# Summing three vector pairs on VectorE before TensorE contracts them, and moving one scalar pair to GpSimd

## The diff under test

One letter of the division of scalar duos turns from D to P, and GpSimd gets a fifth buffer. VectorE's first three vector duos (three components, same weights) are added into the first one's buffer; TensorE contracts only this sum, and raises the counter of summed duos by three. The places of the vector duos in TensorE's step are set anew.

```diff
-    SS, VV = "PPPPDDDDDDDDDDDD", "DDDDPPPPPPPP"
+    SS, VV = "PPPPPDDDDDDDDDDD", "DDDDPPPPPPPP"
-    NB = {"D": 6, "P": 4}
+    NB = {"D": 6, "P": 5}
-    VV_AT = {0: (0, 1), 1: (2,), 2: (3, 4), 3: (5,), 4: (6, 7), 5: (8,), 6: (9, 10), 7: (11,)}
+    VV_AT = {0: (0, 3), 2: (4, 5), 3: (6,), 4: (7, 8), 5: (9,), 6: (10,), 7: (11,)}
+    FOLDED = 3
+                def fold(c, b):
+                    first, second, third = (duo["D"][(NS["D"] + k) % NB["D"]] for k in range(FOLDED))
+                    dve.wait_ge(made_d, c * len(OF["D"]) + NS["D"] + FOLDED)
+                    nc.vector.tensor_tensor(first[:, :, :], first[:, :, :], second[:, :, :], ALU.add).then_inc(folded, 1)
+                    dve.wait_ge(folded, 2 * c + 1)
+                    nc.vector.tensor_tensor(first[:, :, :], first[:, :, :], third[:, :, :], ALU.add).then_inc(folded, 1)
                             if VV[q] == "D":
                                 pairs_vector(*c, q)
+                        fold(*c)
-                    pe.wait_ge(made[e], c * len(OF[e]) + OF[e].index(q) + 1)
+                    if q == len(SS):
+                        pe.wait_ge(folded, 2 * c + 2)
+                    else:
+                        pe.wait_ge(made[e], c * len(OF[e]) + OF[e].index(q) + 1)
-                    ins.then_inc(duo_summed, 1)
+                    ins.then_inc(duo_summed, FOLDED if q == len(SS) else 1)
```

More of the change, by code:

```diff
@@ L640, in stage_edges0 @@
          p2_made, msg_made, made_d, made_p, duo_summed, y_made, y_used, y_summed, u_copied, r_copied, same_made, added,
-         zeroed, agg_cleared, stored, scalar_spread, vector_spread, rest_spread) = (
+         zeroed, agg_cleared, stored, scalar_spread, vector_spread, rest_spread, folded) = (
             sem("e0_" + n) for n in (
@@ L645, in stage_edges0 @@
                 "u_copied", "r_copied", "same_made", "added", "zeroed", "agg_cleared", "stored",
-                "scalar_spread", "vector_spread", "rest_spread"))
+                "scalar_spread", "vector_spread", "rest_spread", "folded"))
         made = {"D": made_d, "P": made_p}
```

## The program it belongs to

```python
u0 = einsum('nu,nv,uvw->nw', xs, a0, Wu_ss) * INV64 \
   + einsum('nui,nvi,uvw->nw', xv, a1, Wu_vv) * (INV_SQRT3 * INV32)
u1 = einsum('nu,nvi,uvw->nwi', xs, a1, Wu_sv) * INV_SQRT2048 \
   + einsum('nui,nv,uvw->nwi', xv, a0, Wu_vs) * INV_SQRT2048
```

## Where the time went without the edit

| what | before |
|---|---|
| time, median of 3 | 4972.98 us (4964.15 to 4978.13) |
| profiled execution, its time / span | 4964.39 / 4962.6 us |
| TensorE busy, whole span | 4487.9 us (90%) |
| VectorE busy | 3704.4 us (75%) |
| GpSimd busy | 3690.7 us (74%) |
| contraction of VectorE's duos, L1037 | 789.5 us, 3200 records (four to a duo) |
| contraction of GpSimd's duos, L1037 | 592.6 us, 2400 records |
| VectorE scalar duos, L890 | 600 of 1202 ns |
| GpSimd scalar duos, L825 | 200 of 2905 ns |
| GpSimd vector duos, L834 | 400 of 3061 ns |

### Profiler output for the unedited kernel

How to read it: one execution, slowest core, us unless ns; L and a number is a source line. 1 busy time by engine, 2 the same in 40 slices (tenths; PEclk the granted TensorE clock), 3 DMA queues, 4 the chain that set the end, 5 groups by cost and what they waited for, 6 DMA issues and landing times. The chain is left out here.

```text
span 4962.6 us, 77270 instructions
## 1 busy us (share of the span) xinstructions
PE 4487.9 (90%) x23237; PEld 2122.9 (43%) x23237; DVE 3704.4 (75%) x6065; ACT 1522.2 (31%) x3266; POOL 3690.7 (74%) x2051
## 2 busy tenths in 40 slices
PE   4888699999999999999999999999577777778999
PEld 2666233333333333333333233332376667765665
DVE  3888588888888888888888888888444444437886
ACT  4555111111111111111111111110366666635775
POOL 1223688888888888888888888886577777764666
PEclk9888799999999999999999999999777777778999
DMA  6887777777777777777777777776233333337885
GB/s 190 290 289 249 192 191 196 187 194 198 192 200 197 200 200 190 192 191 192 198 194 198 194 198 200 194 191 170 46 62 62 61 62 62 62 35 302 310 309 220
DMA packets 621652, 901.00 MB, mean 182 GB/s; under 512 B 211382, under 2 KB 564897, under 8 KB 621566
## 3 DMA queue, kind: packets, MB, share of 16 engines
q1 hardware_dynamic: 403663, 813.16, 56.5%
q0 software_dynamic: 214400, 85.00, 11.6%
q10 hardware_dynamic: 3503, 1.79, 0.2%
HBM read 656.85 MB, written 241.31 MB: 181 GB/s over the span
## 5 line engine op out<-in xcount | busy, mean ns | idle before, releaser
L834 POOL TENSOR_TENSOR e_duoP<-e_x_v,e_a_v 128x1000 f32<-128x1000 f32 x400 | 1067.7, 3061 | 20.1 <-PE e_ps_u L1037 20.1
L927 DVE TENSOR_TENSOR e_prod<-e_ps_y,e_a_v 128x1500 f32<-128x1500 f32 x400 | 687.3, 1718 | 266.2 <-PE e_ps_r L1094 261.8
L1037 PE MATMUL e_ps_u<-e_duoD,t_w_pair 128*64 128x500 f32 x3200 | 789.5, 599 | 0.0
L890 DVE TENSOR_TENSOR e_duoD<-e_x_s,e_a_s 128x1000 f32<-128x1000 f32 x600 | 679.9, 1202 | 11.0 <-DMA e_a_s<-a_s 9.5
L927 DVE TENSOR_TENSOR e_prod<-e_ps_y,e_x_v 128x1500 f32<-128x1500 f32 x400 | 683.4, 1709 | 0.0
L1037 PE MATMUL e_ps_u<-e_duoP,t_w_pair 128*64 128x500 f32 x2400 | 592.6, 600 | 17.5 <-POOL e_duoP L825 17.5
L849 POOL DMA_INDIRECT x<-e_total,e_put x200 | 415.2, 2076 | 258.8 <-issue 162.1
L825 POOL TENSOR_TENSOR e_duoP<-e_x_s,e_a_s 128x1000 f32<-128x1000 f32 x200 | 497.5, 2905 | 21.0 <-DMA e_a_s<-a_s 17.2
L981 ACT COPY e_sums<-e_ps_u 128x500 f32<-128x500 f32 x50 | 28.8, 576 | 1348.3 <-PE e_ps_u L1037 1348.3
L815 POOL DMA_INDIRECT e_rows<-h,e_ends x200 | 364.9, 1824 | 96.4 <-issue 69.4
L1083 PE MATMUL e_ps_y<-e_sT,t_w_vec 64*128 64x500 f32 x1600 | 431.0, 626 | 3.8 <-DVE e_prod L927 3.8
(11 more groups left out here) (201 smaller groups left out, 8181.4 us busy)
## 6 DMA issues: line engine op xcount, KB each, us to landing
e_a_v<-a_v SPq DMA_DIRECT2D x600, 250.0 KB, 5.1
e_a_s<-a_s SPq DMA_DIRECT2D x400, 250.0 KB
e_x_v<-x_v SPq DMA_DIRECT2D x300, 250.0 KB, 6.0
e_x_s<-x_s SPq DMA_DIRECT2D x200, 250.0 KB
n_pre<-agg SPq DMA_DIRECT2D x49, 768.0 KB, 6.6
n_odd<-agg_odd SPq DMA_DIRECT2D x49, 768.0 KB, 7.6
agg<-e_zero SPq DMA_DIRECT2D x200, 187.5 KB
agg_odd<-e_zero SPq DMA_DIRECT2D x200, 187.5 KB
```

Source lines behind the costliest of these rows:

```text
L834: nc.gpsimd.tensor_tensor(out[:, :, :], bcast(x_v[:, i, k, :], 1, 2), a_v[:, i, 2 * m:2 * m + 2, :], ALU.mult).then_inc(made_p, 1)
L890: nc.vector.tensor_tensor(out[:, :, :], bcast(x_s[:, k, :], 1, 2), a_s[:, 2 * m:2 * m + 2, :], ALU.mult).then_inc(made_d, 1)
L927: nc.vector.tensor_tensor(prod[y % 3][:, :, :], bcast(w, 1, 3), by, ALU.mult).then_inc(y_used, 1)
L1037: ins = nc.tensor.matmul(ps_u[half, 0:GE], T["w_pair"][:, first + n, :], x[:, n, :], start=(q == 0), stop=(q == len(BOTH) - 1))
```

## Timing with the edit

The kernel now needs 2.8% more time.

| | before | after |
|---|---|---|
| time, median | 4969.6 us (4964.15 to 4978.13, 4 runs) | 5110.87 us (5081.06 to 5125.58, 4 runs) |
| profiled execution, span | 4962.6 us | 5079.1 us |

The change makes the kernel slower: ratio 1.0281, 95% interval 1.0254 to 1.0309, 141 us by the medians. The profiled execution was the fastest of the four and shows 116.5 us of it, or 2.3 us for each of the 50 steps.

The account below looks back on a forecast made before the run. GpSimd was to become the limit: a 61.0 us cycle, 1.9 us above today's step (97 us in all), less 0.7 us of landing waits, left 1.2 us a step, 60 us; predicted 5035 us, range 4900 to 5085.

Parts of the forecast that it names:

- TensorE saves about 1.8 us a step: First edge stage: the fold takes two of 28 pairs off TensorE, about 1.8 us a step; alone worth 90 us.
- VectorE takes 1.2 us more and, having 86 us of 600 idle, makes at most a small wait: Ahead of VectorE's weighing: two additions less one product, net 1.2 us a step, mostly absorbed by idle time.
- GpSimd's own round of 61.0 us, 60.2 with shorter landing waits, sets the step: GpSimd's gather-to-gather cycle plus the fifth product makes 61.0 us, 1.9 above today's step; GpSimd becomes the limit.
- The 58.49 us that it started from: GpSimd's cycle before the change, first gather to first gather, taken to hold no wait for TensorE.
- the 2.5 of the forecast: Fifth scalar product on GpSimd: adds 2.5 us behind the last scatter, where it covers no landing waits.
- Landing waits shrink by 0.7 us a step: GpSimd's scatter waits shrink some 0.7 us when meeting other traffic, leaving 1.2 us a step, 60 us.
- The other side, that slack absorbs the product and 90 us are saved: Rival: GpSimd's waits are slack; fifth buffer and shorter step absorb the product, 4885 us; faster was given 0.2.

## Afterwards

### Why the prediction was wrong

The forecast had the direction, slower, and the part that causes it, GpSimd's fifth product. It said 60 us and at most 112; 141 us came. In what follows VectorE's block is its work from the compare (`e_same`) over its products and, after the change, the fold's two additions, up to the first weighing (`e_prod`); the weighing stretch is the rest of a step.

- **TensorE saves about 1.8 us a step: right.** The weighing stretch, which TensorE paces, went from 36.2 to 34.4 us in the steps shown. The saving never reached the end, since VectorE's block grew by more: TensorE waits 1.7 us a step for the first weighing behind the block, and 0.6 us for the next.
- **VectorE takes 1.2 us more and, having 86 us of 600 idle, makes at most a small wait: this step failed.** The 1.2 us was right as work (2.4 us for the additions, 1.1 us off for a product), but the idle time lies in the weighing stretch, where VectorE waits for TensorE. The block has next to none, and it grew from 22.8 to 27.4 us in two steps compared, from 23.0 to 26.9 us on average over 1200 to 3200 us: beside the work, some 3 us more of standing still behind GpSimd. The forecast had no term for that.
- **GpSimd's own round of 61.0 us, 60.2 with shorter landing waits, sets the step: this step failed too, in its mechanism.** The step of the profiled execution came out at 61.4 us (59.04 and 116.5 / 50), near that sum by luck, and not as GpSimd's round: in a step without waits for TensorE that took 59.5 us (2033.91 to 2093.39), and in others GpSimd waited for TensorE. The 58.49 us that it started from was a short round, too; the next one in the same trace took 61.3 us (2086.16 to 2147.45), 4.56 us of it idle before one scatter. The fifth product itself lengthened GpSimd's scalar run by 2.2 us (12.13 against 9.91), near the 2.5 of the forecast, but it costs by when it ends: VectorE's compare and scalar products stand still while GpSimd runs products that read SBUF. Filling the buffer with zeros in place of the product, which writes SBUF and reads nothing of it, gave back 92 of the 141 us, to 5018.6 us; cutting the product to 32 of 500 columns gave back 93.
- **Landing waits shrink by 0.7 us a step: they did shrink.** GpSimd's idle time before its scatters at 1200 to 3200 us fell from 155.2 us in 136 scatters to 112.7 in 131, from 4.6 to 3.4 us a step with its four scatters; that other traffic is the reason, no run shows. The term brought the forecast down from 97 to 60 us, but GpSimd's round was not what the time followed; without it, the forecast would still have been 44 us short.
- **The other side, that slack absorbs the product and 90 us are saved: did not come.**

The main cause of the slowdown is thus the fifth GpSimd product as a blocker of VectorE. Undisturbed, the compare and the scalar products would need 14.1 us a step before and 13.0 after, with a product less; they took 16.5 and 18.4 us. So VectorE stood still 2.4 us a step before and 5.4 us after, 3.0 us more. With 2.4 us for the additions, 1.1 us off for the product and 1.8 us off for TensorE that makes 2.5 us a step, some 125 us in 50 steps; the profiled executions differ by 116.5 us. What is left of the 141 us lies in executions that were not profiled.

The other runs bear it out: where the fold stands and GpSimd works on a fifth buffer, the longer VectorE stood still, the longer the kernel took. The standstill was 3.1 us a step at 5018.6 us with zeros filled in and 3.3 at 5017.6 with the product cut to 32 columns, which are alike, 4.8 at 5083.9 with the products laid into the buffers so that each waits for the fourth before it, 5.4 at 5110.9 in the change, and 6.3 (222.4 us in 32 compares, 395.0 us in 352 products) at 5167.0 with a buffer order that made GpSimd wait in the middle of the step. By the ratios of the times, about 37 us of the loss hang on the order of the buffers; why another order shortens the standstill stays open.

The two halves of the change don't add. The fold alone made 5255.2 us, the fifth product alone 5176.6 us, both together 5110.9 us. In the kernel before, VectorE's block fitted between GpSimd's scalar run and its vector products with 2.6 us to spare (2044.45 to 2047.07). The fold alone pushed the second addition into the vector products, where it took 6.40 us in place of 1.20, and TensorE waited 4.58 us. In the change GpSimd comes later and VectorE has a product less, so the additions keep clear (2111.41 against 2112.78 in one step).

### What to carry to other kernels

Before work goes from VectorE to GpSimd, look at whether the same kind of VectorE operation changes its duration with what GpSimd does beside it: a compare of one size at 0.67 to 4.61 us in the trace before was the sign. Idle time of an engine counts only in the stretch where the new work falls; here VectorE had next to none there. Where two engines exclude each other, as here, each half of a change run alone can be slower than both, so the cost is read from when the stretches meet, not from sums of busy time.

### What the runs showed of the hardware

A VectorE operation with both inputs in SBUF stands still while GpSimd runs products that read SBUF. In some steps the compare was held over several products in a row, up to 6.95 us in the change, until 0.55 us after the last; in others, where GpSimd had just waited for TensorE, the two engines took turns, and a VectorE product took 3.3 us in place of 1.12. GpSimd's fills, which only write, let the compare run.

Short stops cost TensorE more than their length. With the fold alone it idled 4.58 us, and the two pairs after that took 3.60 us against 1.90; the granted clock over 2060 to 2065 us was 0.50, the 1.2 GHz level of the two, and 1.00 again from 2065 us. In the change, with idle times of up to 1.7 us, the granted clock stayed at 1.00 in most steps, but behind two waits of 1.64 and 0.59 us it was 0.50 at 1685.2 to 1688.6 us.
